# Interleaving the weight folding of a gated attention layer with its first token tile

## The edit

The eight norm_b @ W_h slices (now `p0_brow`) no longer run together ahead of phase 1. TensorE computes slice s of that row directly before slice s of tile 0. On VectorE `p0_chain(s)` adds it to b_h and folds norm_g into that slice of W_h, slices 0 to 3 within the list of tile 0 and 4 to 7 within that of tile 1. TensorE does not wait for W_h before its first small matmuls. The loads of x follow the two small round trips through HBM (brow_sp, rrev_sp), which now need W_qk but not W_h. The wait of hv on evictions changes: before, each even slice waited until all earlier slices were evicted; now every slice waits for the last-but-one. The x buffers go from 10 to 8 and the scratch for squares from 2 to 1; b_h is loaded by GpSimd with a cast to bf16, ahead of W_qk and W_h; the small parameter loads are grouped in other waits. The debug parts and declarations of the diff are left out.

```diff
@@ -65,7 +65,7 @@
     NG = NT // 2
     NS = NT // 4
     L = 8
-    XB = L + 2
+    XB = L
 
     nc = bass.Bass("TRN2", target_bir_lowering=False)
 
@@ -161,7 +161,12 @@
 
     es_p1a = contextlib.ExitStack()
     alloc(es_p1a, "xt", [128, XB * DM], F32)
-    alloc(es_p1a, "sqscr", [128, 2 * DM], BF16)
+    alloc(es_p1a, "sqscr", [128, DM], BF16)
+    alloc(es_p1a, "bh_bf", [1, 2 * HID], BF16)
+    alloc(es_p1a, "r4", [128, 4], F32)
+    alloc(es_p1a, "hank", [128, 512], F32)
+    alloc(es_p1a, "nb_bf", [128, DC], BF16)
+    alloc(es_p1a, "ng_fm", [128, DC], F32)
 
     es_p0 = contextlib.ExitStack()
     alloc(es_p0, "oh", [NB, 512], F32)
@@ -180,14 +185,7 @@
     alloc(es_p0, "qb", [128, 4], F32)
     alloc(es_p0, "bo_f32", [1, DM], F32)
     alloc(es_p0, "b2_f32", [1, DM], F32)
-    es_p0r = contextlib.ExitStack()
-    alloc(es_p0r, "bh_f32", [1, 2 * HID], F32, side="right")
-    alloc(es_p0r, "r4", [128, 4], F32, side="right")
-    alloc(es_p0r, "hank", [128, 512], F32, side="right")
-    alloc(es_p0r, "nb_bf", [128, DC], BF16, side="right")
-    alloc(es_p0r, "ng_fm", [128, DC], F32, side="right")
     es_p0.close()
-    es_p0r.close()
 
     es_p1 = contextlib.ExitStack()
     alloc(es_p1, "n0", [128, 3 * DM], BF16)
@@ -293,24 +291,22 @@
         return bass.AP(t[:].tensor, off, dims)
 
     C0 = {"t": 0, "v": 0, "s": 0}
-    NPAR = 13
+    NPAR = 12
 
     def emit_sync(sync):
         sync.dma_start(out=T["ng_tm"][:], in_=ap2(ng_h, 0, [[128, DC], [1, 128]])).then_inc(S["sPar"], 16)
         sync.dma_start(out=T["nb_tm"][:], in_=ap2(nb_h, 0, [[128, DC], [1, 128]])).then_inc(S["sPar"], 16)
-        sync.dma_start(out=T["bh_f32"][:], in_=ap2(bh_h, 0, [[4096, 1], [1, 2 * HID]])).then_inc(S["sPar"], 16)
         sync.dma_start(out=T["bqk_f32"][:], in_=ap2(bqk_h, 0, [[1, 128], [1, 1]])).then_inc(S["sPar"], 16)
+        sync.dma_start(out=T["qg_tm"][:], in_=qg_h[:, :]).then_inc(S["sPar"], 16)
         sync.wait_ge(S["sPar"], 64)
-        sync.dma_start(out=T["qg_tm"][:], in_=qg_h[:, :]).then_inc(S["sPar"], 16)
         sync.dma_start(out=T["qb_tm"][:], in_=qb_h[:, :]).then_inc(S["sPar"], 16)
         sync.dma_start(out=T["rel"][:], in_=rel_h[:, :]).then_inc(S["sPar"], 16)
         sync.dma_start(out=T["oh"][:], in_=oh_h[:, :]).then_inc(S["sPar"], 16)
+        sync.dma_start(out=T["ident"][:], in_=ident_h[:, :]).then_inc(S["sPar"], 16)
         sync.wait_ge(S["sPar"], 128)
-        sync.dma_start(out=T["ident"][:], in_=ident_h[:, :]).then_inc(S["sPar"], 16)
         sync.dma_start(out=T["ones1"][:], in_=ones_h[:, :]).then_inc(S["sPar"], 16)
         sync.dma_start(out=T["c128"][:], in_=c128_h[:, :]).then_inc(S["sPar"], 16)
         sync.dma_start(out=T["id32"][:], in_=id32_h[:, :]).then_inc(S["sPar"], 16)
-        sync.wait_ge(S["sPar"], 192)
         sync.dma_start(out=T["b1_tm"][:], in_=ap2(b1_h, 0, [[128, 32], [1, 128]])).then_inc(S["sPar"], 16)
         sync.dma_start(out=T["bo_f32"][:], in_=ap2(bo_h, 0, [[DM, 1], [1, DM]])).then_inc(S["sPar2"], 16)
         sync.dma_start(out=T["b2_f32"][:], in_=ap2(b2_h, 0, [[DM, 1], [1, DM]])).then_inc(S["sPar2"], 16)
@@ -501,6 +497,8 @@
         ddump(dbg_h["dbg_rrev"], rrev_sp[:])
 
     def emit_gpsimd(gp):
+        gp.dma_start(out=T["bh_bf"][:], in_=ap2(bh_h, 0, [[4096, 1], [1, 2 * HID]])).then_inc(S["sQK"], 16)
+        gp.wait_ge(S["sQK"], 16)
         gp.dma_start(out=T["wqk"][:].rearrange("p (c q) -> p c q", c=DC),
                      in_=ap2(wqk_h, 0, [[QKD, 128], [128 * QKD, DC], [1, QKD]])).then_inc(S["sQK"], 16)
         for g in range(8):
@@ -546,9 +544,6 @@
     def emit_tensor(tn):
         ID = T["ident"][:]
         tn.wait_ge(S["sPar"], 16 * NPAR)
-        tn.wait_ge(S["sQK"], 16)
-        for g in range(8):
-            tn.wait_ge(swh[g], 16)
         specs = [("ng_tm", DC, 1536), ("nb_tm", DC, 1544), ("qg_tm", 4, 1552),
                  ("qb_tm", 4, 1556), ("b1_tm", 32, 1560)]
         for i, (nm, kdim, off) in enumerate(specs):
@@ -557,35 +552,45 @@
                            start=(i == 0), stop=(i == len(specs) - 1),
                            skip_group_check=True)
         mm.then_inc(S["c0t"], 1)
-        for s in range(8):
-            wge(tn, "c0v", CVD["nbbf"] + s)
-            for c in range(DC):
-                mm = tn.matmul(E0[0:1, 0:512],
-                          T["nb_bf"][:, c:c + 1],
-                          T["wh"][:, c * 2 * HID + s * 512:c * 2 * HID + (s + 1) * 512],
-                          start=(c == 0), stop=(c == DC - 1))
-            mm.then_inc(S["c0t"], 1)
+        for c in range(4):
+            mm = tn.matmul(E0[:, 1024 + c:1024 + c + 1],
+                      T["oh"][:, c * 128:(c + 1) * 128],
+                      T["rel"][:, :],
+                      start=(c == 0), stop=(c == 3), skip_group_check=True)
+        mm.then_inc(S["c0t"], 1)
+        tn.wait_ge(S["sQK"], 32)
+        wge(tn, "c0v", CVD["nbbf"])
         for c in range(DC):
             mm = tn.matmul(E0[0:1, 512:512 + QKD],
                       T["nb_bf"][:, c:c + 1],
                       T["wqk"][:, c * QKD:(c + 1) * QKD],
                       start=(c == 0), stop=(c == DC - 1))
         mm.then_inc(S["c0t"], 1)
-        for c in range(4):
-            mm = tn.matmul(E0[:, 1024 + c:1024 + c + 1],
-                      T["oh"][:, c * 128:(c + 1) * 128],
-                      T["rel"][:, :],
-                      start=(c == 0), stop=(c == 3), skip_group_check=True)
-        mm.then_inc(S["c0t"], 1)
 
         if phases < 1:
             return
-        wge(tn, "c0v", CV_FOLDS_DONE[0])
+
+        def p0_brow(s):
+            tn.wait_ge(swh[s], 16)
+            if s == 1:
+                wge(tn, "c0v", BROWQK_CV[0])
+            if s >= 1:
+                wge(tn, "c0v", BHADD_CV[s - 1])
+            wge(tn, "c_hvev", s - 1)
+            pslc = E0[0:1, (s % 2) * 512:(s % 2) * 512 + 512]
+            for c in range(DC):
+                mm = tn.matmul(pslc,
+                          T["nb_bf"][:, c:c + 1],
+                          T["wh"][:, c * 2 * HID + s * 512:c * 2 * HID + (s + 1) * 512],
+                          start=(c == 0), stop=(c == DC - 1))
+            mm.then_inc(S["c0t"], 1)
 
         def p1_T(u):
             if not (0 <= u < NT):
                 return
             sl3 = (u % 3) * DM
+            if u == 0:
+                wge(tn, "c0v", R4_CV[0])
             wge(tn, "c_n0", u + 1)
             wge(tn, "c_Tev", 2 * u - 1)
             for c in range(4):
@@ -604,6 +609,8 @@
             if not (0 <= u < NT):
                 return
             sl2 = (u % 2) * DM
+            if u == 0:
+                wge(tn, "c0v", WQK_CV[0])
             wge(tn, "c_Tev", 2 * u + 2)
             wge(tn, "c_lkvadd", u - 1)
             for c in range(DC):
@@ -615,8 +622,9 @@
 
         def p1_hv(t, s):
             sl2 = (t % 2) * DM
-            if s % 2 == 0:
-                wge(tn, "c_hvev", 8 * t + s)
+            if t == 0:
+                wge(tn, "c0v", FOLD_CV[s])
+            wge(tn, "c_hvev", 8 * t + s - 1)
             if t == 0 and s == 0:
                 wge(tn, "c_Tev", 2)
             pslc = E0[:, (s % 2) * 512:(s % 2) * 512 + 512]
@@ -652,6 +660,17 @@
         p1_qk(0)
         for t in range(NT):
             p1_T(t + 1)
+            if t == 0:
+                for s in range(8):
+                    p0_brow(s)
+                    p1_hv(0, s)
+                    if s == 1:
+                        p1_qk(1)
+                    elif s == 2:
+                        p1_linkT(0)
+                    elif s == 3:
+                        p1_linkv(0)
+                continue
             p1_hv(t, 0)
             p1_hv(t, 1)
             p1_qk(t + 1)
@@ -810,15 +829,14 @@
         sc.wait_ge(S["sPar"], 16 * NPAR)
         sc.activation(T["s128"][:], T["c128"][:], AF.Sqrt).then_inc(S["c0s"], 1)
         C0["s"] += 1
-        wge(sc, "c0v", CV_FOLDS_DONE[0])
-        wge(sc, "c0t", 11)
         if phases < 1:
+            wge(sc, "c0v", CV_FOLDS_DONE[0])
             return
 
         def stats_sq(u):
             D["x1"].wait(sc, u)
-            wge(sc, "c_sqst", u - 1)
-            sc.activation(T["sqscr"][:, (u % 2) * DM:(u % 2 + 1) * DM],
+            wge(sc, "c_sqst", u)
+            sc.activation(T["sqscr"][:],
                           T["xt"][:, (u % XB) * DM:(u % XB + 1) * DM],
                           AF.Square, accum_out=T["sumsq"][:, u:u + 1]).then_inc(S["c_sqst"], 1)
 
@@ -880,6 +898,8 @@
             stats_sq(u)
             if u % 4 == 3:
                 sqrt_batch(u // 4)
+        wge(sc, "c0v", EARLY_CV[0])
+        wge(sc, "c0t", 2)
         p1_n0(0)
         p1_n0(1)
         p1_ev(0)
@@ -1050,38 +1070,27 @@
         wge(ve, "c0v", 2)
         ve.tensor_copy(T["nb_bf"][:], T["nb_fm"][:]).then_inc(S["c0v"], 1); cv += 1
         CVD["nbbf"] = cv
-        for s in range(8):
-            wge(ve, "c0t", s + 2)
-            ve.tensor_tensor(T["bh_f32"][0:1, s * 512:(s + 1) * 512],
```

(62 more changed lines are left out.)

## The program it belongs to

```python
# attention layer, one sequence x [4096, 1024], fp32
normed = (x - mu) * rsqrt(var + 1e-5) * norm_g + norm_b
hv = silu(normed @ W_h + b_h)            # W_h [1024, 4096]
v, gate = hv[..., :2048], hv[..., 2048:]
qk = silu(normed @ W_qk + b_qk)          # W_qk [1024, 128]
quad_q, lin_q, quad_k, lin_k = (qk * qk_gamma[h] + qk_beta[h] for h in range(4))
# per group of 256 tokens
attn = square(relu(quad_q @ quad_k.T / 256 + rel_pos_bias))
out = gate * (attn @ v + lin_q @ (lin_k.T @ v / n))
x = layernorm(x + out @ W_o + b_o + x)
x = layernorm(x + relu(x @ W1 + b1) @ W2 + b2)
```

## Where the time went without the edit

| what | value |
|---|---|
| time, median of 2 | 2479.74 us (2478.92 to 2480.55) |
| the profiled execution's own time | 2476.57 us |
| its span (slowest core, core 2) | 2475.0 us (cores 2462.4 to 2475.0) |
| TensorE (PE) busy | 2024.7 us, 82% of the span |
| ScalarE (ACT) busy | 728.5 us, 29% |
| VectorE (DVE) busy | 541.4 us, 22% |
| share of the chain that ended last: PE / ACT / DVE / DMA | 73% / 7% / 6% / 4% |
| TensorE idle before the bias matmuls L623, all of phase 1 | 94.2 us, of it 81.3 us ended by the eviction L865 |
| mean granted TensorE clock, core 2 | 0.946 |

### Profiler output for the unedited kernel

How to read it: one execution, slowest core, us unless ns; L and a number is a source line. 1 busy time by engine, 2 the same in 40 slices (tenths; PEclk the granted TensorE clock), 3 DMA queues, 4 the chain that set the end, 5 groups by cost and what they waited for, 6 DMA issues and landing times.

```text
span 2475.0 us, 27942 instructions; the slowest of 8 cores (2462.4 to 2475.0 us)
## 1 busy us (share of the span) xinstructions
PE 2024.7 (82%) x9498; PEld 861.6 (35%) x9498; DVE 541.4 (22%) x1127; ACT 728.5 (29%) x1192; POOL 96.6 (4%) x177
## 2 busy tenths in 40 slices
PE   0348888888888865888888858989898989898988
PEld 0113333333333322333333323434343434343433
DVE  0332121221221112444444510202020202020202
ACT  0033333333333212333333422222222222223231
POOL 1001111111111100000000000000000000000000
PEclk9869999999999987999999979999999999999999
DMA  9454443443433457666666534111111101020101
GB/s 136 74 143 115 116 123 111 119 124 99 123 95 92 99 146 228 194 197 188 194 193 185 185 106 136 51 29 58 32 54 29 57 18 67 20 77 7 55 13 52
DMA packets 125173, 256.28 MB, mean 104 GB/s; under 512 B 57614, under 2 KB 66119, under 8 KB 122985
## 3 DMA queue, kind: packets, MB, share of 16 engines
q1 hardware_dynamic: 80794, 129.42, 16.8%
q10 hardware_dynamic: 27648, 92.29, 11.7%
q0 software_dynamic: 16592, 32.78, 8.8%
HBM read 188.64 MB, written 112.20 MB: 122 GB/s over the span
## 4 chain that ended last, share of the span: by engine, by line
PE 73%; ACT 7%; DVE 6%; issue 6%; DMA 4%; another core or an unknown queue 3%; SPq 1%; DVEq 1%; ACTq 0%
PE E L626 19%; PE E L787 18%; PE E L770 17%; PE E L738 10%; PE E L623 4%; ACT h L996 2%; ACT vt L865 2%; DVE sums L1218 1%; PE E L645 1%; DMA xt<-x 1%; PE E L717 1%; PE E L733 1%; DVE pre L1214 1%; DMA w<-w1bf_sp 1%
## 5 line engine op out<-in xcount | busy, mean ns | idle before, releaser
L770 PE MATMUL E<-xfm,w 128*128 128x512 bf16 x2048 | 461.3, 384 | 73.9 <-ACT h L996 59.4
L626 PE MATMUL E<-wh,nfm 128*128 128x512 bf16 x2048 | 515.5, 397 | 0.0
L787 PE MATMUL E<-w,h 128*128 128x512 bf16 x2048 | 453.2, 379 | 0.0
L770 PEld LDWEIGHTS E<-xfm,w 128*128 128x128 bf16 x2048 | 198.5, 99 | 335.3 <-issue 112.1
L787 PEld LDWEIGHTS E<-w,h 128*128 128x128 bf16 x2048 | 195.2, 98 | 241.1 <-issue 14.6
L626 PEld LDWEIGHTS E<-wh,nfm 128*128 128x128 bf16 x2048 | 185.0, 101 | 260.2 <-issue 91.1
L996 ACT ACTIVATE h<-E,b_fm 128x512 bf16<-128x512 f32 x256 | 173.4, 686 | 320.0 <-PE E L770 320.0
L738 PE MATMUL E<-wo,gfm 128*128 128x512 bf16 x1024 | 253.3, 404 | 0.0
L1251 DVE TENSOR_TENSOR pre<-E,x2r 128x1024 f32<-128x1024 f32 x32 | 39.2, 1225 | 865.3 <-PE E L787 865.3
L623 PE MATMUL E<-bh_eff_bf,ones 1*128 1x512 bf16 x256 | 100.9, 394 | 94.2 <-ACT vt L865 81.3
L872 ACT ACTIVATE gt<-E 128x512 f32<-128x512 f32 x128 | 76.4, 597 | 261.0 <-PE E L626 261.0
(11 more groups left out here) (110 smaller groups left out, 1152.9 us busy)
## 6 DMA issues: line engine op xcount, KB each, us to landing
g_sp<-gt ACTq DMA_DIRECT2D x64, 512.0 KB, 3.2
g<-g_sp ACTq DMA_DIRECT2D x64, 512.0 KB, 5.9
xt<-x SPq DMA_DIRECT2D x32, 512.0 KB, 4.6
v_sp<-vt SPq DMA_DIRECT2D x32, 512.0 KB, 2.9
v<-v_sp SPq DMA_DIRECT2D x32, 512.0 KB, 5.5
x2t<-x SPq DMA_DIRECT2D x32, 512.0 KB, 4.3
x_sp<-x2f ACTq DMA_DIRECT2D x32, 512.0 KB, 5.4
x2r<-x_sp SPq DMA_DIRECT2D x32, 512.0 KB, 4.8
```

The lines of the kernel that those rows point to most:

```text
L626: mm = tn.matmul(pslc, T["nfm"][:, sl2 + c * 128:sl2 + (c + 1) * 128], T["wh"][:, c * 2 * HID + s * 512:c * 2 * HID + (s + 1) * 512], star ...
L770: mm = tn.matmul(ps, T["w1"][:, dc * 4096 + ci * 128:dc * 4096 + (ci + 1) * 128], T["xfm3"][:, (Ti % 2) * 4 * DM + dc * 512:(Ti % 2) * 4 * ...
L787: mm = tn.matmul(ps, T["h1"][:, ci * 512 + tt * 128:ci * 512 + (tt + 1) * 128], T["w2"][:, ci * DM + h * 512:ci * DM + (h + 1) * 512], sta ...
```

## Expected

The prediction took TensorE to bound the kernel in phase 1, with phase 2 carrying the gain through. It summed 2480 - 52 (tiles) - 8 (start) = 2420 us, range 2394 to 2450 us.

## Timing with the edit

Change in run time: -2.2%.

The changed kernel took 2426.23 us against 2478.96 us of the kernel before, medians of the executions timed side by side. The ratio is 0.9783, with a 95% interval of 0.9770 to 0.9797: 2.2% faster.

A forecast was written before the change was run, and what follows sets the result against it.

The forecast's parts named there:

- steady gain: Phase 1 tiles: the looser hv wait removes about 1.7 us of TensorE idle time a tile, 52 us over 31 tiles.
- The start: Everything up to the end of tile 0: it ends near 175 us instead of near 183, 8 us earlier.
- the price of a slice in tile 0: Tile 0: row, addition, eight folds, hv and semaphores run serially, 7.3 us a slice, 58 us for eight.
- The strongest way to the other side: Tile 0 slices take 11 us or more, x arrives late, eviction waits return elsewhere: 2495 us; chance of slower 0.03.

## Afterwards

### Why the prediction was right, and where only its sum was

**The main cause: one wait.** The gain comes from letting a slice of hv wait only for the last-but-one eviction of its two PSUM buffers. With that wait alone put into the kernel before, the kernel took 2405.3 us (ratio 0.9706 to the kernel before); with only the old wait put back into the changed kernel the ratio was 1.0052. The prediction had named this wait as the gain, and the mechanism was right.

**The size of the steady gain: 52 us forecast, 69.7 us measured.** The forecast added up the idle time that the looser wait removes: 1.7 us a tile, with about 1.1 us kept ahead of slice 2, since ScalarE cannot evict slice 0 before it has evicted qk. The pitch at full clock fell from 22.02 to 20.22 us, 1.80 us a tile or 54 us in thirty, and 1.15 us stayed, so this term was right. What it left out is the clock. The tile from which the pitch of 23.6 us was read was itself one of 20 in 30 at a granted clock of 0.93; a tile at full clock took 22.0. Two neighbours of the kernel before:

```profile
740.71:762.73 22.02, 19.21 (x94) 7.89 (x94) 3.70 (x6) 7.13 (x12) 2.67 (x6) 1.00 0.35 100
762.73:786.38 23.65, 20.84 (x93) 8.21 (x94) 3.70 (x6) 7.13 (x12) 2.65 (x6) 0.93 0.38 94
```

The columns are the stretch and its length, busy us of PE, PEld, DVE, ACT and POOL, the clock, the DMA share and GB/s. Both tiles do the same work; the second spends 1.6 us more on it. In the changed kernel only 4 of 30 tiles are at 0.93, so 16 tiles x 1.6 us, 25 us, are gained besides. About 10 us of that are given back in the six tiles with ScalarE's square-root batch: such a tile takes 22.65 us at full clock and 24.2 to 24.7 at 0.93, against 20.22 for the others. Beyond pitch and clock the six cost about 5 us before and 15 after. In the one that was looked at, ScalarE waits 2.21 us for VectorE's reciprocal and loads activation tables twice (1.28 us each) between two evictions, and TensorE stands idle 1.78 us for the eviction behind them. 54 + 25 - 10 is the 69.7 us within a microsecond.

The Trainium skill, page "TensorE: Matmul & The Clock Gate", section "A second HAM failure mode: psum-queue depth-cycling", describes a kernel in which TensorE idles briefly between matmul groups as it cycles through PSUM, so that its clock swings between the two levels. The traces here agree: with gaps of 1.64, 0.79 and 0.39 us in every tile 20 of 30 tiles held a stretch at the lower level (1.2 GHz), and with only 1.15 us left 4 did, all of them with the square-root batch and its longer waits. The Trainium skill, page "Perfetto Trace Analysis", section "Matmuls", advises rotating groups through PSUM banks so that evictions overlap the next group. The traces agree, with an addition: the slices before rotated through two buffers already, and the wait at every even slice kept the overlap from half of them.

**The start: 8 us gained in the forecast, 18 us lost in the measurement.** The failed step is the price of a slice in tile 0. The prediction took the row, addition, folds and slice of tile 0 to be serial, which they are, at 7.3 us in all; they measured 10.1. Addition and folds were as forecast (0.67 and 2.1 to 2.2 us; the working given for the folds makes 1.9, the figure used was 2.1). The row and the slice were priced at full clock, 2 and 2.2 us, but TensorE stood idle 3.14 us in every 10 and its granted clock was 0.69 over tile 0, so that in most slices the row took 2.9 and the slice 4.1 us. From the first fold to tile 1 it took 82 us instead of 66. The first fold also came 11 us late, at 118.7 instead of 108: the first eight x tiles were complete at 102.7 us, where the forecast had estimated 95, and 16 us passed from there to the fold, not 13. The forecast had the wait for x tile 8, which the 8 buffers bring; that load took 8.1 us. It put some 8 us more on slice 4 for x tile 9 and a copy on VectorE; the idle time there was 3.6 us longer than at the other slices.

That it was the serial chain, with the waits for x that stood within it, and not the early loads was tested: with rows, additions and folds moved ahead of tile 0, and all else as changed, slice 0 still started at 117.1 us, tile 0 took 22.3 us instead of 79.7, and the kernel took 2362.5 us (ratio 0.9531).

**The sum.** Forecast was -52 - 8 + 0; measured is -69.7 + 18.0 - 2.4. Two errors, of 18 us in the tiles and 26 us in the start, almost cancelled. The tiles went the way that was forecast, the start went the other way; that the 2426 us lie within 6 us of the forecast 2420 is luck. The strongest way to the other side that the prediction named, priced at 2495 us without a sum, was that the serial chain lets the clock fall in tile 0, to 11 us a slice, and that the eviction waits return. That happened nearly in full (10.1 us), but the eviction waits did not come back. Phases 2 and 3 passed the gain on, as forecast: the stretch from tile 31 to the end is 1594.0 us before and 1591.6 after.

### What to carry to other kernels

With two PSUM buffers, group n must wait for the eviction of group n-2 only; a wait for all evictions at every second group costs the eviction's latency each time, and here some clock on top. Work that is needed once and is serial across two engines belongs where the consumer still waits for data, not between the consumer's own steps: the same rows and folds made tile 0 some 57 us longer when they ran inside it, and ahead of it only the last of them, about 7 us, came behind the x loads. Read a tile's pitch over many tiles with the granted clock beside it, before a sum is built on one tile.

### What the runs showed of the hardware that was not expected

- The low clock of TensorE reacts to small changes in short gaps. With 1.64, 0.79 and 0.39 us of idle time in a tile, 20 of 30 tiles were at 0.93. With only the first cut to 1.15 us it was 5 of 30; with only the other two removed, 4 of 30; with both, 4 of 30. In the changed start with the old wait put back, the same gaps gave 17 of 30. Leaving out the six tiles with the square-root batch, which have longer waits of their own, it is 14 of 24 with all the gaps, in both starts; none, 2 and none of 24 in the three shortened forms, apart from one at 0.96 right behind the slow tile 0. Neighbouring tiles with the same three gaps ran at either clock, so the gaps of the tile alone do not decide.
- A tile that holds such a low stretch costs 1.6 us more (23.6 against 22.0 us). In one of them the granted clock was 0.50 from 633.5 to 636.5 us of the span; it had fallen just behind the 1.64 us gap, when TensorE was busy again.
- The small round trips through HBM are slow while large loads run: the write of rrev_sp took 1.43 us in the kernel before, with the DMA engines nearly idle, and 16.36 us in the changed one, with their share at 0.97 to 1.23. The Trainium skill, page "DMA: Bandwidth & Descriptors", section "Queues, rings and completion order", says that each DMA engine takes turns between its queues, packet by packet; the longer time fits that, but no run here separates it from other causes.
